# Residual and output rows of four neighbouring tokens per partition, and every fourth column of z held by TensorE

## The chip, the core and the metric

The kernel runs on one core of one Trainium2 chip. The metric is the device time of one execution in microseconds (us), smaller is better. TensorE does the matmuls into PSUM, VectorE (DVE in the profile), ScalarE (ACT) and GpSimd (POOL) the element-wise work, and SyncE (SP) issues every DMA.

## What is computed

Input x is 32 batches of 512 tokens of 256 features, in float32. A state-space block and then a quantised linear layer are added to it:

```python
u = silu(depthwise_conv(lin(layernorm(x), w1)))          # along the 512 tokens
delta = softplus(lin(u, dl_w, dl_b))
A_cum = cumprod(exp(-delta * lin(u, A_w, A_b)), axis=1)
h = cumsum(lin(u, B_w, B_b) * A_cum, axis=1)             # 512 hidden channels
s = lin(h, C_w, C_b) + lin(u, D_w, D_b)
z = s * silu(lin(s, w2))
x1 = x + s + lin(z, w3)
xn = layernorm(layernorm(x1), eps=1e-3) * ln_gamma + ln_beta
gamma = max(abs(xn))                                     # over all 32 batches
out = x1 + clip(xn * 128 / gamma) @ ternary(weight) * (gamma * beta / 128)
```

The maximum over all batches splits the work in two: x1 of every batch has to be there before the first row of the result can be.

## The kernel before, in words

**First part.** One batch is one step, and three batches are under way at once: step t (function step of each engine) ends the front of batch t, does the hidden channels of batch t-1 and the output side of batch t-2. Features lie in partitions and the 512 tokens in the free dimension, since the convolution and the two running sums go along the tokens. All matmuls are exact float32 in effect: each operand is split in a high and a low part of type float32r (names ending in _hi and _lo), and each product is three matmuls (hi by hi, lo by hi, hi by lo). In these the weights are the held operand (loaded into the array by a weight load, PEld), and 512 tokens stream past.

**Where the tokens turn.** The last product of the block, function mix, is the other way round. For x1 the tokens must lie in partitions, so mix holds 128 tokens of z and streams the 256 columns of w3: the sum lands with tokens in partitions. For each half (two token groups e) it first transposes s_buf into the PSUM bank with four matmuls against the identity (line 477, s_buf held, identity streamed) and then adds twelve matmuls of z by w3 (line 488, z_hi, z_hi, z_lo held). Twice a batch that is 8 and 24 matmuls. Before, the held 128 tokens are neighbours in memory: token group i is tokens 128i to 128i+127, and partition p holds token 128i+p.

**After the turn.** DVE adds the residual (add_residual, line 993: x1 = x_res + bank), takes the layer norm statistics of x1 (line 1002), and the row is stored in a scratch tensor with its two statistics (store_x1, line 336; each row is 258 numbers wide, four of them in a partition). x_res is loaded by load_residual (line 317), which waits only for the add of the batch before. x1 is normalised per partition and its running extremes kept; these don't care which token lies where.

**Second part.** From the scratch tensor x1 comes back (load_x1, line 324), is normalised by ACT (line 707), transposed by PE (line 547), scaled by DVE or ACT (lines 1095 and 722), clipped by DVE (line 1131), split, multiplied by the ternary weights (lines 559 and 560), added to x1 by DVE (line 1141) and stored (store, line 330). Twelve buffers (x1_in) hold rows of x1 and become the output in place; their rows are 258 numbers apart also where they are stored from, 256 of them being output.

**What sets the order.** Everything is written out by hand: each engine runs its own step function in program order, with semaphores between engines. PE's order in a step ends with hidden products of batch t-1 and then mix(t-2, 0), mix(t-2, 1); the next step begins with hidden products of the next batch. SP's order in a step is the residual load, the store of x1, sixteen small DMAs that finish a transposition of x (line 298) and four loads of x (line 287).

Of the kernel before, what the change touches and what calls it, by code (L numbers as in the profile page):

```python
# [23 lines left out]
P = 128  # L24
# [30 lines left out]
def build(nc, x, w1T, w2T, w3T, dlT, AT, BT, CT, DT, ffn_w, columns, gamma_row, beta_row, out):  # L55
    B, L, D = x.shape
# [3 lines left out]
    TT = L // P  # L60
# [1 line left out]
    assert (CD, HD, TT) == (2, 4, 4) and L == 512 and B % 8 == 0 and B >= 24  # L62
    col_at, n_cols = column_layout(D, H)

    x_plain = x.rearrange("b (t p) d -> b p t d", p=P)
    x_v = x.rearrange("b (g t p) d -> b p g t d", g=4, p=32)
    out_v = out.rearrange("b (t p) d -> b p t d", p=P)
    scratch = nc.dram_tensor("x1_scratch", [B, P, TT * XW], F32, kind="Internal").ap()

    with ExitStack() as ctx:  # L70
        def sb(name, shape, dt=F32):
            return ctx.enter_context(nc.sbuf_tensor(name, shape, dt))

        def sem(name):
            return ctx.enter_context(nc.semaphore(name))
# [7 lines left out]
        ident = sb("ident", [P, P])  # L83
# [13 lines left out]
        x_in = sb("x_in", [P, 2, TT, D])  # L97
        x_res_row = sb("x_res", [P, TT * XW])
        x_res = x_res_row[:, 0:TT * D].rearrange("p (t d) -> p t d", t=TT)
# [20 lines left out]
        s_buf = sb("s_buf", [P, CD, L])  # L120
# [28 lines left out]
        def batch_at(s):  # L149

            return s if s < KEPT else B - 2 + s - KEPT if s < KEPT + 2 else s - 2
# [22 lines left out]
        d_x = [sem(f"d_x{r}") for r in range(2)]  # L174
# [3 lines left out]
        d_res = sem("d_res")  # L178
        d_xT = [sem(f"d_xT{r}") for r in range(2)]
        v_xT = sem("v_xT")  # L180
        d_w = {n: sem(f"d_w_{n}") for n, _, _ in NAMES}
        d_wf, d_cols, d_rows = sem("d_wf"), sem("d_cols"), sem("d_rows")
        g_const = sem("g_const")
# [24 lines left out]
        def wait(eng, s, value):  # L208

            if isinstance(value, int) and value <= 0:  # L210
                return
            eng.wait_ge(s, value)

        def nth(n, r, slots):

            return 16 // slots * (n - r) + 16
# [5 lines left out]
        def moved(n, r):  # L222

            return P * (n + r)
# [6 lines left out]
        def absent(n):  # L231

            return isinstance(n, int) and not 0 <= n < B
# [4 lines left out]
        def last(n):  # L238

            return isinstance(n, int) and n == B - 1  # L240
# [39 lines left out]
        @block.sync  # L280
        def _(sp):
            def load_x(n, r):

                wait(sp, a_xn, n - 1)
                wait(sp, d_xT[r], moved(n - 2, r))
                for g in range(4):
                    sp.dma_start(x_in[32 * g:32 * g + 32, r, :, :],
                                 x_v[bass.ds(n, 1), :, g].rearrange("o p t d -> (o p) t d")).then_inc(d_x[r], 16)

            def move_x(n, r):  # L290

                if absent(n):
                    return
                sp.wait_ge(v_xT, n)
                groups = x_in[:, r, :, :].rearrange("p t d -> p (t d)").rearrange("p (c j l) -> p c j l", c=CD, j=4)
                for j in range(4):
                    for g in range(4):
                        sp.dma_start(xnT[32 * j:32 * j + 32, :, g * P:(g + 1) * P],
                                     groups[32 * g:32 * g + 32, :, j, :]).then_inc(d_xT[r], 16)

            for g in range(4):
                sp.dma_start(x_in[32 * g:32 * g + 32, 0, :, :], x_plain[0, 32 * g:32 * g + 32]).then_inc(d_x[0], 16)
            w_dram = {"w1": w1T, "dl": dlT, "A": AT, "B": BT, "C": CT, "D": DT, "w2": w2T, "w3": w3T}
            for name, _, _ in NAMES:
                sp.dma_start(raw[name], w_dram[name].rearrange("(k p) o -> p k o", p=P)).then_inc(d_w[name], 16)
                if name == "w1":
                    sp.dma_start(cols[:, :], columns).then_inc(d_cols, 16)
                    load_x(1, 1)
            sp.dma_start(raw_ffn[:, :, 0:D], ffn_w.rearrange("(k p) o -> p k o", p=P)).then_inc(d_wf, 16)
            sp.dma_start(g_row[:, :], gamma_row.partition_broadcast(P)).then_inc(d_rows, 16)  # L310
            sp.dma_start(b_row[:, :], beta_row.partition_broadcast(P)).then_inc(d_rows, 16)

            def load_residual(n):
                if absent(n):
                    return
                wait(sp, v_x1, 2 * n)
                sp.dma_start(x_res[:, :, :], x_plain[bass.ds(n, 1)].rearrange("o p t d -> (o p) t d")).then_inc(d_res, 16)

            def load_x1(s):
                n, r = batch_at(s), s % R1  # L320
                if s >= R1:
                    sp.wait_ge(d_out[r], 16 * (s // R1))
                sp.wait_ge(d_store[n % 2], nth(n, n % 2, 2))
                sp.dma_start(x1_in[r].rearrange("p t d -> p (t d)"),
                             scratch[bass.ds(n, 1)].rearrange("o p f -> (o p) f")).then_inc(d_x1[r], 16)

            def store(s):
                n, r = batch_at(s), s % R1
                sp.wait_ge(q_fin, 2 * s + 2)
                sp.dma_start(out_v[bass.ds(n, 1)].rearrange("o p t d -> (o p) t d"), x1_in[r][:, :, 0:D]).then_inc(d_out[r], 16)  # L330

            def store_x1(n, r):
                if absent(n) or (isinstance(n, int) and n >= B - 2):
                    return
                sp.wait_ge(g_x1stat, n + 1)
                sp.dma_start(scratch[bass.ds(n, 1)].rearrange("o p f -> (o p) f"),
                             x1[:, r, :, :].rearrange("p t d -> p (t d)")).then_inc(d_store[r], 16)

            def step(t, u):
                load_residual(t - 2)  # L340
                store_x1(t - 3, 1 - u)
                if not absent(t + 1) and not (isinstance(t, int) and t == -1):
                    move_x(t + 1, 1 - u)
                if not absent(t + 3):
                    load_x(t + 3, 1 - u)

            step(-1, 1)
            for t in range(B + 2):
                step(t, t % 2)
                if last(t):  # L350
                    load_x1(0)
                    sp.wait_ge(v_xnlo, CD * B)
                    load_x1(1)

            sp.wait_ge(g_hlo, HD * B)
            sp.wait_ge(a_hhi, HD * B)
            for s in range(2, KEPT):
                load_x1(s)
            sp.wait_ge(v_x1, 2 * B)
            load_x1(8)  # L360
            sp.wait_ge(v_reduced, 2)
            load_x1(9)
            load_x1(10)
            sp.wait_ge(q_T, CD * (KEPT + 2))
            load_x1(11)
            for s in range(B):
                store(s)
                if s >= 1 and s + R1 - 1 < B:
                    load_x1(s + R1 - 1)
            for r in range(R1):  # L370
                sp.wait_ge(d_out[r], 16 * len(range(r, B, R1)))
# [3 lines left out]
        def _(pe):  # L375
# [88 lines left out]
            def mix(n, half):  # L464

                if absent(n):
                    return
                if half == 0:
                    pe.wait_ge(a_s, CD * n + CD)
                if absent(n + 2):  # L470
                    pe.wait_ge(a_gate, CD * n + half + 1)
                else:
                    pe.wait_ge(v_conv, CD * (n + 2) + half + 1)

                for e in range(2):
                    for k in range(CD):
                        pe.matmul(mb[:, half, e * D + k * P:e * D + (k + 1) * P],
                                  s_buf[:, k, (2 * half + e) * P:(2 * half + e + 1) * P], ident[:, :],
                                  is_transpose=True, start=(e == 0 and k == 0), stop=True, skip_group_check=True)
                for k in range(CD):  # L480
                    if half == 0:
                        pe.wait_ge(a_zhi, CD * n + k + 1)
                        pe.wait_ge(g_zlo, CD * n + k + 1)
                    for e in range(2):
                        acc = mb[:, half, e * D:(e + 1) * D]
                        tok = slice((2 * half + e) * P, (2 * half + e + 1) * P)
                        for z, w in ((z_hi, w_hi), (z_hi, w_lo), (z_lo, w_hi)):
                            done = pe.matmul(acc, z[:, k, tok], w["w3"][:, k, :], start=False, stop=True,
                                             skip_group_check=True)
                done.then_inc(p_mix, 1)  # L490
# [774 lines left out]
```

## Time and profile before

| what | value |
|---|---|
| median of 3 runs | 1299.88 us (1299.14 to 1300.19) |
| the profiled execution, its own time | 1298.69 us |
| its span in the profile | 1296.9 us |
| DVE busy | 1254.2 us, 97% |
| PE busy | 1215.7 us, 94% |
| PE weight loads busy | 1012.5 us, 78% |
| ACT, POOL busy | 937.3 us (72%), 540.6 us (42%) |
| DMA queues | 103680 packets, 102.02 MB, 26% of 16 DMA engines |

The profile gives busy times of one execution; its span leaves out 1.8 us that lie around it in that execution's own time. Busy of PE is a model of pipelined matmuls whose shown durations overlap: how fast PE goes is read from the distance between the starts of neighbouring matmuls. A weight load overlaps the matmuls before it in the same way. In a row, the tile names behind the arrow are the streamed operand and then the held one.

### The profile page before, as it was taken

The page shows a single profiled execution, that of the slowest core. Times are in us where ns is not written, and L with a number is a line of the kernel's source. Part 1 is how long each engine was busy: PE and PEld are TensorE (multiplying, and loading weights), DVE is VectorE, ACT ScalarE, POOL GpSimd, SP SyncE. Part 2 cuts the span into 40 slices and gives each one's busy share as a digit, 9 for nine tenths or more (in the row PEclk, how much of TensorE's full clock was granted, in tenths as well). Part 3 has the DMA queues.
Part 4 walks back from the last instruction along what each step waited for, and adds up shares of the span by engine and source line. Part 5 has one row for each costly group of instructions (what it writes and reads, how often), then busy time and mean ns, then how long its engine had stood idle before and what let it go on. Part 6 is the DMA issues. An engine that isn't in the chain of part 4 may idle for free. (4 is left out here: it accounts for less than half of the span.)

```text
span 1296.9 us, 20059 instructions
## 1 busy us (share of the span) xinstructions
PE 1215.7 (94%) x6029; PEld 1012.5 (78%) x6029; DVE 1254.2 (97%) x2031; ACT 937.3 (72%) x1560; POOL 540.6 (42%) x520
## 2 busy tenths in 40 slices
PE   3899999999999999999999999999999999967776
PEld 2688888888888888888888888888888888757775
DVE  6989999999999999999999999999999999979998
ACT  5667777777777777777777777777777776657884
POOL 1234434434443444334433434444444433326666
PEclk8899999999999999999999999999999999988999
DMA  6212122222212222212112212212222111134884
GB/s 174 70 33 66 50 62 62 62 61 62 65 49 65 65 65 65 65 50 63 53 60 62 61 62 61 64 53 61 65 65 65 49 46 53 39 125 160 281 261 162
DMA packets 103718, 102.47 MB, mean 79 GB/s; under 512 B 12288, under 2 KB 95232, under 8 KB 103680
## 3 DMA queue, kind: packets, MB, share of 16 engines
q1 hardware_dynamic: 103680, 102.02, 26.0%
q8 instruction: 17, 0.28, 0.1%
q14 instruction: 21, 0.17, 0.0%
HBM read 53.09 MB, written 32.63 MB: 66 GB/s over the span
## 5 line engine op out<-in xcount | busy, mean ns | idle before, releaser
L1201 POOL TENSOR_TENSOR h_lo<-temps,h_hi 128x512 fp32r<-128x512 f32 x128 | 216.5, 1701 | 229.1 <-ACT h_hi L616 229.1
L1209 POOL TENSOR_TENSOR z_lo<-z_buf,z_hi 128x512 fp32r<-128x512 f32 x64 | 82.0, 1300 | 226.9 <-ACT z_hi L683 226.9
L896 DVE TENSOR_TENSOR_SCAN temps<-temps 128x512 f32<-128x512 f32 x128 | 165.7, 1295 | 0.1
L916 DVE TENSOR_TENSOR_SCAN temps<-temps 128x512 f32<-128x512 f32 x128 | 154.8, 1209 | 0.0
L608 ACT ACTIVATE temps<-temps 128x512 f32<-128x512 f32 x128 | 80.6, 630 | 62.3 <-DVE temps L896 59.4
L602 ACT ACTIVATE temps<-temps 128x512 f32<-128x512 f32 x128 | 77.0, 627 | 63.9 <-DVE temps L871 63.7
L384 PE MATMUL hidden_banks<-xs_hi,dl_hi 128*128 128x512 f32 x256 | 102.2, 399 | 12.6 <-DVE xs_lo L972 11.0
L1187 POOL TENSOR_SCALAR x_tmp<-x_mv 128x4 f32<-128x4 f32 x32 | 27.4, 856 | 201.0 <-DVE x_mv L1012 201.0
L450 PE MATMUL misc_banks<-h_hi,C_hi 128*128 128x512 f32 x256 | 103.5, 404 | 5.5 <-POOL h_lo L1201 5.5
L616 ACT ACTIVATE h_hi<-temps 128x512 fp32r<-128x512 f32 x128 | 77.0, 624 | 36.3 <-DVE temps L916 36.3
L386 PE MATMUL hidden_banks<-xs_hi,dl_lo 128*128 128x512 f32 x256 | 102.2, 399 | 0.0
L386 PE MATMUL hidden_banks<-xs_hi,A_lo 128*128 128x512 f32 x256 | 102.2, 399 | 0.0
L385 PE MATMUL hidden_banks<-xs_lo,dl_hi 128*128 128x512 f32 x256 | 102.1, 399 | 0.0
L385 PE MATMUL hidden_banks<-xs_lo,A_hi 128*128 128x512 f32 x256 | 102.0, 398 | 0.0
L452 PE MATMUL misc_banks<-h_hi,C_lo 128*128 128x512 f32 x256 | 101.5, 396 | 0.0
L384 PE MATMUL hidden_banks<-xs_hi,A_hi 128*128 128x512 f32 x256 | 101.5, 396 | 0.0
L451 PE MATMUL misc_banks<-h_lo,C_hi 128*128 128x512 f32 x256 | 101.3, 396 | 0.0
L386 PE MATMUL hidden_banks<-xs_hi,B_lo 128*128 128x512 f32 x256 | 101.0, 395 | 0.0
L385 PE MATMUL hidden_banks<-xs_lo,B_hi 128*128 128x512 f32 x256 | 100.7, 393 | 0.0
L384 PE MATMUL hidden_banks<-xs_hi,B_hi 128*128 128x512 f32 x256 | 100.0, 391 | 0.0
L908 DVE SCALAR_TENSOR_TENSOR temps<-hidden_banks,cols,temps 128x512 f32<-128x512 f32 x128 | 94.5, 738 | 1.3 <-issue 0.6
L888 DVE SCALAR_TENSOR_TENSOR temps<-hidden_banks,cols,temps 128x512 f32<-128x512 f32 x128 | 94.2, 736 | 0.0
(205 smaller groups left out, 3820.8 us busy)
## 6 DMA issues: line engine op xcount, KB each, us to landing
x_in<-x SPq DMA_DIRECT2D x128, 128.0 KB, 2.6
x_res<-x SPq DMA_DIRECT2D x32, 512.0 KB, 3.5
xn<-x_in SPq DMA_DIRECT2D x496, 32.0 KB, 1.9
x_scratch<-x SPq DMA_DIRECT2D x30, 516.0 KB, 2.7
temps<-x_scratch SPq DMA_DIRECT2D x12, 516.0 KB, 4.9
out<-temps SPq DMA_DIRECT2D x12, 512.0 KB, 4.0
out<-x SPq DMA_DIRECT2D x6, 512.0 KB, 3.2
runs<-x_scratch SPq DMA_DIRECT2D x4, 516.0 KB, 4.5
```

The source lines that it names most:

```text
L384: pe.matmul(bank, hi, x_hi[:, k, :], start=(k == 0), stop=False)
L385: pe.matmul(bank, hi, x_lo[:, k, :], start=False, stop=False)
L386: done = pe.matmul(bank, lo, x_hi[:, k, :], start=False, stop=(last and k == kt - 1))
L450: pe.matmul(mb[:, m, :], hi, h_hi[:, r, k, :], start=False, stop=False)
L451: pe.matmul(mb[:, m, :], hi, h_lo[:, r, k, :], start=False, stop=False)
L452: done = pe.matmul(mb[:, m, :], lo, h_hi[:, r, k, :], start=False, stop=(k == HD - 1))
L888: dve.scalar_tensor_tensor(out=delta[:, j % 2, :], in0=hb[:, 3 * (j % 2) + 1, :], scalar=col("A_b", j), in1=delta[:, j % 2, :], op0=ALU.ad ...
L896: dve.tensor_tensor_scan(out=cumul[:, j % 2, :], data0=delta[:, j % 2, :], data1=delta[:, j % 2, :], initial=0.0, op0=ALU.add, op1=ALU.byp ...
L908: dve.scalar_tensor_tensor(out=gated[:, j % 2, :], in0=hb[:, 3 * (j % 2) + 2, :], scalar=col("B_b", j), in1=cumul[:, j % 2, :], op0=ALU.ad ...
L916: dve.tensor_tensor_scan(out=hsum[:, j % 2, :], data0=gated[:, j % 2, :], data1=gated[:, j % 2, :], initial=0.0, op0=ALU.add, op1=ALU.bypa ...
L1201: pool.tensor_tensor(h_lo[:, r, j, :], hsum[:, j % 2, :], h_hi[:, r, j, :].bitcast(F32), ALU.subtract).then_inc(g_hlo, 1)
L1209: pool.tensor_tensor(z_lo[:, m, :], z_buf[:, m, :], z_hi[:, m, :].bitcast(F32), ALU.subtract).then_inc(g_zlo, 1)
```

## The change

x1's four tokens in a partition are no longer p, 128+p, 256+p and 384+p but 4p to 4p+3. The residual load reads them as one run of 4 KB in a partition, and the output is written to a run of 4 KB. For the tokens to arrive so, mix takes as its held operand every fourth column of s_buf, z_hi and z_lo, starting at column 2*half + e. The step between the 128 held columns is then 16 bytes and not 4. Nothing else in the program is altered; the scratch tensor keeps its shape, and the first load of x keeps the old order of tokens, under the name x_tiles.

```diff
-    x_plain = x.rearrange("b (t p) d -> b p t d", p=P)
+    x_tiles = x.rearrange("b (t p) d -> b p t d", p=P)
+    x_rows = x.rearrange("b (p t) d -> b p t d", p=P)
     x_v = x.rearrange("b (g t p) d -> b p g t d", g=4, p=32)
-    out_v = out.rearrange("b (t p) d -> b p t d", p=P)
+    out_v = out.rearrange("b (p t) d -> b p t d", p=P)
...
-                sp.dma_start(x_in[32 * g:32 * g + 32, 0, :, :], x_plain[0, 32 * g:32 * g + 32]).then_inc(d_x[0], 16)
+                sp.dma_start(x_in[32 * g:32 * g + 32, 0, :, :], x_tiles[0, 32 * g:32 * g + 32]).then_inc(d_x[0], 16)
...
-                sp.dma_start(x_res[:, :, :], x_plain[bass.ds(n, 1)].rearrange("o p t d -> (o p) t d")).then_inc(d_res, 16)
+                sp.dma_start(x_res[:, :, :], x_rows[bass.ds(n, 1)].rearrange("o p t d -> (o p) t d")).then_inc(d_res, 16)
...
                         pe.matmul(mb[:, half, e * D + k * P:e * D + (k + 1) * P],
-                                  s_buf[:, k, (2 * half + e) * P:(2 * half + e + 1) * P], ident[:, :],
+                                  s_buf[:, k, 2 * half + e:L:TT], ident[:, :],
                                   is_transpose=True, start=(e == 0 and k == 0), stop=True, skip_group_check=True)
...
-                        tok = slice((2 * half + e) * P, (2 * half + e + 1) * P)
+                        tok = slice(2 * half + e, L, TT)
                         for z, w in ((z_hi, w_hi), (z_hi, w_lo), (z_lo, w_hi)):
                             done = pe.matmul(acc, z[:, k, tok], w["w3"][:, k, :], start=False, stop=True,
```

No instruction moves on any engine. What the change does to SP's DMAs shows in the form of the residual load, in the order of SP's instructions at the fourth step of the first part, before:

```order
L317 DMA x_res<-x 128x4x256
L336 DMA x_scratch<-x 128x1032
L298 DMA xn<-x_in 32x2x128 x16
L287 DMA x_in<-x 32x4x256 x4
```

and after it:

```order
L318 DMA x_res<-x 128x1024
L337 DMA x_scratch<-x 128x1032
L299 DMA xn<-x_in 32x2x128 x16
L288 DMA x_in<-x 32x4x256 x4
```

The load of x_res is now one run of 1024 numbers in each of 128 partitions where it was four of 256; the DMAs around it are as before, and so is their order.

## Rows read from the trace of the kernel before

**Rows 1.** The page's busy times: engine, busy us, share of the span, instructions.
```profile
PE 1215.7 (94%) x6029; PEld 1012.5 (78%) x6029; DVE 1254.2 (97%) x2031; ACT 937.3 (72%) x1560; POOL 540.6 (42%) x520
```
**Rows 2.** Busy us by stretch: length, engines, PE clock, DMA share; two steps, then the second part.
```profile
504.60:539.28 34.68, 34.45 (x168) 28.42 (x166) 34.68 (x58) 25.53 (x43) 14.38 (x14) 1.00 0.21 61
539.28:573.95 34.67, 34.46 (x168) 28.42 (x166) 34.67 (x58) 25.52 (x43) 14.37 (x14) 1.00 0.21 61
...
1184.00:1288.00 104.00, 78.32 (x628) 72.80 (x628) 104.00 (x148) 85.11 (x161) 70.80 (x56) 1.00 0.77 252
```
**Rows 3.** Timeline of PE over mix, half 0: start, duration, what.
```profile
504.25 0.60 PE L477 MATMUL misc_banks<-ident,s_buf 128*128 128x128 f32 x4
504.60 0.36 PE L488 MATMUL misc_banks<-w_hi,z_hi 128*128 128x256 f32 x1
504.80 0.28 PE L488 MATMUL misc_banks<-w_lo,z_hi 128*128 128x256 f32 x1
...
505.98 0.28 PE L488 MATMUL misc_banks<-w_hi,z_lo 128*128 128x256 f32 x1
506.10 0.60 PE L477 MATMUL misc_banks<-ident,s_buf 128*128 128x128 f32 x4
...
507.84 0.28 PE L488 MATMUL misc_banks<-w_hi,z_lo 128*128 128x256 f32 x1
507.95 0.40 PE L384 MATMUL hidden_banks<-xs_hi,dl_hi 128*128 128x512 f32 x1
```
**Rows 4.** Timeline of PE: the only wait of that step.
```profile
517.98 0.40 PE L451 MATMUL misc_banks<-h_lo,C_hi 128*128 128x512 f32 x1
518.22 0.39 PE L452 MATMUL misc_banks<-h_hi,C_lo 128*128 128x512 f32 x1
518.83 0.47 PE L450 MATMUL misc_banks<-h_hi,C_hi 128*128 128x512 f32 x1 [0.23 <-POOL h_lo L1201]
```
**Rows 5.** Groups by line, weight loads: busy us, mean ns, idle before.
```profile
L488 PEld LDWEIGHTS misc_banks<-w_hi,z_lo 128*128 128x128 f32 x256 | 49.1, 192 | 0.0
L477 PEld LDWEIGHTS misc_banks<-ident,s_buf 128*128 128x128 f32 x256 | 31.1, 141 | 4.3
```
**Rows 6.** Groups by line, DVE: a reduction of runs 1 KB apart, and unbroken reads.
```profile
L938 DVE TENSOR_REDUCE ext<-runs 128x256 f32<-128x1024 f32 x2 | 3.8, 1911 | 0.0
L840 DVE TENSOR_REDUCE scal<-s_buf 128x1 f32<-128x512 f32 x1 | 0.7, 686 | 0.9 <-DMA s_buf<-ffn_w 0.9
```
**Rows 7.** Timeline of DVE: the two residual adds of that batch.
```profile
507.63 0.66 DVE L993 TENSOR_TENSOR x<-x_res,misc_banks 128x512 f32<-128x512 f32 x1
512.18 0.66 DVE L993 TENSOR_TENSOR x<-x_res,misc_banks 128x512 f32<-128x512 f32 x1
```
**Rows 8.** Timeline of SP: the issue of the next residual load.
```profile
512.87 0.39 SPq L317 DMA_DIRECT2D x_res<-x  x1
```
**Rows 9.** DMA issues: count, KB each, median us to landing.
```profile
x_res<-x SPq DMA_DIRECT2D x32, 512.0 KB, 3.5
x_scratch<-x SPq DMA_DIRECT2D x30, 516.0 KB, 2.7
...
out<-x SPq DMA_DIRECT2D x6, 512.0 KB, 3.2
```
**Rows 10.** Waits of SP's queue: us in total, times, longest.
```profile
SPq L324 <- DMA out<-x_extra: 4.0, 1, 4.0
SPq L324 <- DMA out<-temps: 3.4, 5, 1.7
...
SPq L371 <- DMA out<-x: 2.5, 1, 2.5
```
**Rows 11.** Groups by line from 1190 us: ACT's normalisation of loaded rows.
```profile
L707 ACT ACTIVATE x_in<-temps 128x256 f32<-128x256 f32 x32 | 16.5, 590 | 0.0
```
**Rows 12.** Timeline of PE: two neighbouring matmuls of 512 columns.
```profile
502.18 0.39 PE L384 MATMUL hidden_banks<-xs_hi,B_hi 128*128 128x512 f32 x1
502.41 0.39 PE L385 MATMUL hidden_banks<-xs_lo,B_hi 128*128 128x512 f32 x1
```

## The prediction

> **What bounds the kernel now.** I read the busy times first [rows 1]: DVE at 97% and PE at 94% both stand near the whole span, so neither can be called free without looking at a step. The windows of two steps of the first part [rows 2] settle which leads: a step takes 34.68 and 34.67 us, DVE is busy in all of it, and PE in 34.45 and 34.46 us at a granted clock of 1.00, which is 2.4 GHz. DVE sets the pace, and PE is right behind it. How far behind is read from PE's timeline, where the starts of neighbours count, not the overlapping durations. In one step there is a single wait [rows 4]: a matmul starts 0.61 us after its neighbour where the pair before stands 0.24 us apart, so some 0.37 to 0.4 us. I take **0.4 us as PE's slack in a step**. Nothing that costs PE less than that in a batch shows in the time; nearly all that costs it more does, 32 times.
>
> In the second part DVE is busy for 104.00 of 104.00 us, PE for 78.32, and the DMA engines for 0.77 of it [rows 2]. DVE leads there by itself.
>
> **The change, part by part.**
>
> *The residual load* (512 KB, 32 times). Its runs grow from 1 KB to 4 KB on both sides. It lands in 3.5 us after issue, and the store of x1 to the scratch tensor, which has one run of 4128 bytes in a partition, in 2.7 us [rows 9], so it may land up to 0.8 us earlier. It is issued at 512.87 us [rows 8] for an add that comes a step after the one at 507.63 [rows 7], at about 542.3. Some 29 us cover it: worth 0. If that cover were gone it would cost its landing of 3.5 us.
>
> *The output* (512 KB, 32 times). The runs are 4 KB in the output tensor, but the rows in the buffers stay 258 numbers apart, so pieces of 1 KB on the inner side remain, and I expect the same packets. The last store is waited for with 2.5 us at the end [rows 10]. By the two kinds of store [rows 9], 3.2 against 2.7 us, it could gain 0.5 us at best; for a loss I allow the same. I take 0. SP's queue also waits 4.0 and 3.4 us for a store to land before it reloads a buffer [rows 10]. ACT, which reads the reloaded rows, shows 0.0 us idle before that work [rows 11], so this is covered too: 0.
>
> *The held operand* (8 loads of s_buf and 24 of z in a batch). This is the part with a price. First what the block costs now [rows 3]. Half 0 of mix runs from 504.25 to 506.10, 1.85 us. From 504.80 to 505.98 there are ten distances of 118 ns between z matmuls; twelve at that pace are 1.42 us, and 0.43 us is left for the four transposes, 108 ns each. So now every held block of 128 columns is loaded beside the matmul before it, in at most 108 to 118 ns. The loads are shown as 192 and 141 ns long [rows 5], longer than the pace, so these durations contain a latency that overlaps, and say little on how long the read itself blocks the next load. The trace does not show whether the read takes nearly all of the 108 ns or much less, nor any held operand with a step between its columns. Both ends must come from other rows.
>
> Lower end: the read costs no more than it now does, or has room. Cost 0.
> Upper end: the only instruction of this kernel that reads numbers each far from the last is a DVE reduction [rows 6]. It takes 1911 ns for 1024 numbers, 1.87 ns each; an unbroken reduction takes 686 ns for 512, 1.34 ns each, a ratio of 1.39. If a held column costs what a number costs there, 128 of them take 239 ns. If only the ratio carries over to a full 108 ns, it is 150 ns. The middle of 150 and 239 is 195 ns. I take it when I take a penalty at all: no row is nearer to one than to the other.
>
> With 195 ns a load, the loads set PE's pace in mix:
> - 24 of z: 24 x (195 - 118) = 1.85 us a batch
> - 8 of s_buf: 8 x (195 - 108) = 0.70 us
> - together 2.55 us, of which PE's slack of 0.4 us hides a part: 2.15 us a batch
> - x 32 batches = 69 us
>
> At 150 ns the same sum is 24 x 32 + 8 x 42 = 1.10 us, less 0.4, x 32 = 23 us. At 239 ns it is 2.90 + 1.05 = 3.95, less 0.4, x 32 = 114 us.
>
> A single batch's delay is no trouble to DVE: the adds stand at 507.63 and 512.18 [rows 7], and mix's halves end at about 506.3 and 508.1 [rows 3], 1.3 and 4 us ahead. It is the repeated load on PE that counts. What is late next are PE's hidden products of the following step, and DVE then waits for them. PE's wait of [rows 4] disappears.
>
> DVE's rows [rows 6] show that numbers 1 KB apart cost 1.39 times as much as neighbours there. The Trainium skill (Advanced Engine Details and Errata, SBUF Cachelines) says that this memory is read in lines of 16 bytes and that an access needs at least two hits on a line to hide its latency; the step of 16 bytes made here gives one hit, so by this rule the change is charged for every held column. As an estimate, a doubling from 108 to 216 ns would make the sum 24 x 98 + 8 x 108 ns = 3.2 us a batch, less 0.4, or 90 us in all, where my value from the rows makes it 69.
>
> **Sum.** Against the profiled execution's own 1298.69 us (its span of 1296.9 and 1.8 us around it, 1.2 us below the median of the runs shown): 1298.7 + 69 = **1368 us**, with 1322 and 1413 at the two ends of the penalty.
>
> **The rivals.**
>
> *The reads have room* (no change). Streamed operands are float32 numbers too, and 512 of them go by in 0.23 us [rows 12], 0.45 ns each. If that is what PE's way to the memory can do, a load of 128 now needs 57 ns of its 108, and even at twice the price, 115 ns, it stays within the 118 ns of a z matmul and costs the transposes 8 x 7 ns, 0.06 us a batch: inside the slack. The point from which it fails is a load of 128 ns, where 24 x 10 + 8 x 20 ns fill the slack of 0.4 us. Time 1298.7 us. For it: the measured rate of the streamed side. Against it: the held side is another read with its own rate, shown by no row; the transposes stream only 128 columns, a quarter of 512, and yet take 108 ns and not 57, so something in them is slower than streaming, and the load is a candidate.
>
> *The stores are worth something after all* (faster). If runs of 4 KB in the output let stores land so much sooner that the waits for reloading shrink to nothing and ACT and DVE were in truth held by them, the most to be had is 4.0 + 3.4 us of waits and 0.5 us at the end [rows 9, 10]: 1298.7 - 7.9 = 1290.8 us. It needs at least a third of that to be seen. Against it: ACT idles 0.0 us before the loaded rows [rows 11] and DVE is busy in all of the window [rows 2].
>
> *The output isn't what it is said to be*: if the inner side keeps 1 KB pieces, only the residual load has larger packets. The time is the same as in the other cases, since both are hidden.
>
> **How the numbers follow.** About 0.2% (2.6 us) is what a measurement of this kernel can tell from no change. The penalty that reaches PE's pace, my forecast, gets 0.52: a broken read costs more on the one engine where the trace has one. The reads with room get 0.40, for the fast streamed side. Stores that pay get 0.08, against two rows. Slower is 0.52, same 0.40, faster 0.08. The likeliest case gives 1368 us, with 1322 to 1413 as its own range. The range over all must hold the unchanged time as well, so it goes from 1297 to 1400: it leaves out the faster case and the last part of the upper end, 0.1 or so together.
>
> **What would show it.** If the forecast is right, the starts of z matmuls in mix stand 150 to 239 ns apart (118 now), a half of mix takes 2.4 to 3.8 us (1.85 now), a step 35.4 to 38.2 us (34.67 now), DVE has idle time with PE as its releaser, and the idle PE time before line 450 is gone. If the starts stay at 118 ns, the forecast is wrong at its one step, the price of a stepped load, and the time is unchanged. A step that grows while those starts don't would mean something that I haven't named. The residual load should show 128 packets in place of 512 and land in about 2.7 us; stores of the output should land as before.

## The result and the profile after

The changed kernel takes **1370.14 us** (median of 4, 1369.34 to 1370.79) against 1299.51 us (median of 4): ratio 1.0545, 95% interval 1.0532 to 1.0559, 70.6 us slower. The forecast was 1368 us. The total came out well, but in part by luck: its terms missed in opposite directions, as the experiments show.

The profile's page for the changed kernel gives the span, the busy times and the packets:

```profile
span 1368.0 us, 20059 instructions
...
PE 1290.7 (94%) x6029; PEld 1102.2 (81%) x6029; DVE 1257.4 (92%) x2031; ACT 936.8 (68%) x1560; POOL 540.5 (40%) x520
...
DMA packets 91430, 102.47 MB, mean 75 GB/s; under 512 B 12288, under 2 KB 78848, under 8 KB 91392
```

DVE has the same work as in [rows 1], 1257 against 1254 us, in a longer span. PE's busy time grew by 75 us. The windows of two steps of the first part, to be laid beside [rows 2], have the same columns:

```profile
502.13:539.05 36.92, 36.92 (x165) 31.36 (x165) 34.79 (x58) 25.49 (x42) 14.37 (x14) 1.00 0.20 59
539.05:575.97 36.92, 36.92 (x165) 31.36 (x165) 34.80 (x58) 25.49 (x42) 14.38 (x14) 1.00 0.19 57
```

The roles have changed: PE is busy in all of a step of 36.92 us (34.67 before), at the same granted clock of 1.00, and DVE in 34.79 of it. 2.25 us more in a step, 32 times, are 72 us: all of the loss. The timeline of PE over mix shows where they are, against [rows 3]:

```profile
532.49 0.63 PE L478 MATMUL misc_banks<-ident,s_buf 128*128 128x128 f32 x4
532.88 0.47 PE L489 MATMUL misc_banks<-w_hi,z_hi 128*128 128x256 f32 x1
533.19 0.40 PE L489 MATMUL misc_banks<-w_lo,z_hi 128*128 128x256 f32 x1
...
535.52 0.40 PE L489 MATMUL misc_banks<-w_hi,z_lo 128*128 128x256 f32 x1
535.76 0.66 PE L478 MATMUL misc_banks<-ident,s_buf 128*128 128x128 f32 x4
...
538.82 0.40 PE L489 MATMUL misc_banks<-w_hi,z_lo 128*128 128x256 f32 x1
539.05 0.40 PE L385 MATMUL hidden_banks<-xs_hi,dl_hi 128*128 128x512 f32 x1
```

From 533.19 to 535.52 there are ten distances of 233 ns between z matmuls, where there were ten of 118. Half 0 of mix takes 3.27 us and half 1 takes 3.29, against 1.85 each before. Twelve at 233 ns are 2.80 us, which leaves 0.47 to 0.49 us for four transposes: 120 ns each, 12 more than before. The groups of weight loads say the same in their shown durations (mean ns behind the comma), against [rows 5]:

```profile
L489 PEld LDWEIGHTS misc_banks<-w_hi,z_lo 128*128 128x128 f32 x256 | 84.4, 330 | 0.0
...
L478 PEld LDWEIGHTS misc_banks<-ident,s_buf 128*128 128x128 f32 x256 | 38.7, 208 | 2.4
```

DVE now waits. First its longest waits over the whole kernel, then ACT's longest on PE from 300 to 900 us (us in total, times, longest):

```profile
DVE s_lo L925 <- ACT s_buf L672: 45.8, 32, 3.9
DVE s_lo L925 <- ACT s_hi L672: 25.8, 32, 1.9
```

```profile
ACT s_hi L672 <- PE misc_banks L453: 39.2, 16, 2.5
```

DVE waits once each batch for both copies of s that ACT makes (71.6 us together, in a kernel that is 70.6 us slower), and ACT for the state product of PE. So the delay is felt at the split of s, some 12 and 18 us after mix ends at 502.13 us in this trace, and not at the hidden products that I named. Why it shows at this place in DVE's order and not sooner was not tested. PE's own wait of [rows 4] has gone.

The DMA side, to be read against [rows 9]:

```profile
x_res<-x SPq DMA_DIRECT2D x32, 512.0 KB, 3.3
...
x_scratch<-x SPq DMA_DIRECT2D x30, 516.0 KB, 2.6
...
out<-x SPq DMA_DIRECT2D x6, 512.0 KB, 3.4
```

There are 12288 packets fewer, which is 384 for each of 32 residual loads: 128 in place of 512. None is saved by the output, as forecast from its buffers' rows, which stay 258 numbers apart. The load lands 0.2 us earlier, the store not.

### The profile page after: what moved, and what is told of

Read it like the earlier page. It is cut to its first block and busy times, and to the rows that moved or that the text cites. A ratio compares the mean times of both kernels' runs of the same rounds, so it can differ in the third digit from the quotient of the medians.

```text
span 1368.0 us, 20059 instructions
## 1 busy us (share of the span) xinstructions
PE 1290.7 (94%) x6029; PEld 1102.2 (81%) x6029; DVE 1257.4 (92%) x2031; ACT 936.8 (68%) x1560; POOL 540.5 (40%) x520
## 2 busy tenths in 40 slices
DMA packets 91430, 102.47 MB, mean 75 GB/s; under 512 B 12288, under 2 KB 78848, under 8 KB 91392
## 5 line engine op out<-in xcount | busy, mean ns | idle before, releaser
L897 DVE TENSOR_TENSOR_SCAN temps<-temps 128x512 f32<-128x512 f32 x128 | 160.2, 1252 | 0.1
L917 DVE TENSOR_TENSOR_SCAN temps<-temps 128x512 f32<-128x512 f32 x128 | 154.9, 1210 | 0.0
L489 PE MATMUL misc_banks<-w_hi,z_hi 128*128 128x256 f32 x256 | 107.0, 418 | 5.0 <-POOL z_lo L1210 5.0
L925 DVE TENSOR_TENSOR s_lo<-s_buf,s_hi 128x512 fp32r<-128x512 f32 x64 | 44.3, 692 | 71.7 <-ACT s_buf L672 45.8
L489 PE MATMUL misc_banks<-w_hi,z_lo 128*128 128x256 f32 x256 | 101.7, 397 | 0.0
L489 PE MATMUL misc_banks<-w_lo,z_hi 128*128 128x256 f32 x256 | 101.5, 397 | 0.0
```

The costliest lines, as they stand in the source:

```text
L897: dve.tensor_tensor_scan(out=cumul[:, j % 2, :], data0=delta[:, j % 2, :], data1=delta[:, j % 2, :], initial=0.0, op0=ALU.add, op1=ALU.byp ...
L917: dve.tensor_tensor_scan(out=hsum[:, j % 2, :], data0=gated[:, j % 2, :], data1=gated[:, j % 2, :], initial=0.0, op0=ALU.add, op1=ALU.bypa ...
```

## The experiments

The theory after the result: the held z is nearly the whole cost, because a weight load whose held columns lie each in a line of memory of its own takes 233 ns and no longer fits beside a matmul of 256 streamed columns; s_buf, the loads and the stores cost next to nothing. The rivals: that the DMA side gives time back which hides a larger cost; that the loads of s_buf carry the share the prediction gave them; and that the step itself, or the distance, is what is charged. The kernel before was timed beside the experiments at 1299.34, 1298.86 and 1299.85 us.

### The loads and stores alone

The changed kernel, with the held operands put back:

```diff
-                                  s_buf[:, k, 2 * half + e:L:TT], ident[:, :],
+                                  s_buf[:, k, (2 * half + e) * P:(2 * half + e + 1) * P], ident[:, :],
...
-                        tok = slice(2 * half + e, L, TT)
+                        tok = slice((2 * half + e) * P, (2 * half + e + 1) * P)
```

> Only the loads and stores of the change: residual and output rows of four neighbouring tokens, the held operands unbroken as before, so residual and output no longer fit the tokens of the sum. Theory (the DMA side is hidden, the held operand is the whole cost): 1299.5 us, within 0.2% of before, with 12288 packets fewer. Rival (the DMA side gives time back, and hides a part of a larger cost in mix): 1290 to 1296 us.

Measured: 1299.83 us, ratio 1.0004 (0.9995 to 1.0013), with 91430 packets and the residual load landing in 3.3 us. The fewer packets are worth nothing that this can tell (about 1 us). Nothing is given back that could hide a larger cost.

### The held z alone, and the held s_buf alone

Both are edits of the kernel before. First z:

```diff
-                        tok = slice((2 * half + e) * P, (2 * half + e + 1) * P)
+                        tok = slice(2 * half + e, L, TT)
```

> Only z_hi and z_lo are held with every fourth column; s_buf, loads and stores as before (tokens of the two sums no longer match). Theory (the 24 loads of z are nearly all of it): matmuls of z 233 ns apart, mix 2.8 us longer in a batch, 1366 to 1370 us. Rival (as the prediction had it, the eight loads of s_buf carry a quarter): about 1347 us.

Measured: 1367.32 us, ratio 1.0528 (1.0513 to 1.0542). From its PE timeline, the start of mix, three neighbours 240 and 230 ns apart, and the first matmul after mix:

```profile
531.97 0.60 PE L477 MATMUL misc_banks<-ident,s_buf 128*128 128x128 f32 x4
...
532.64 0.40 PE L488 MATMUL misc_banks<-w_lo,z_hi 128*128 128x256 f32 x1
532.88 0.40 PE L488 MATMUL misc_banks<-w_hi,z_lo 128*128 128x256 f32 x1
533.11 0.40 PE L488 MATMUL misc_banks<-w_hi,z_hi 128*128 128x256 f32 x1
...
538.46 0.40 PE L384 MATMUL hidden_banks<-xs_hi,dl_hi 128*128 128x512 f32 x1
```

Then s_buf:

```diff
-                                  s_buf[:, k, (2 * half + e) * P:(2 * half + e + 1) * P], ident[:, :],
+                                  s_buf[:, k, 2 * half + e:L:TT], ident[:, :],
```

> Only s_buf is held with every fourth column; z, loads and stores as before (tokens of the two sums no longer match). Theory (the loads of s_buf still nearly fit beside a transpose: 12 ns each, 0.1 us a batch, inside PE's slack): 1299.5 us, same as before. Rival (the prediction's term of 87 ns each, 0.70 us a batch less 0.4): 1309 us.

Measured: 1298.69 us, ratio 1.0000 (0.9991 to 1.0009). z alone costs 68.0 us of the 70.6, and s_buf by itself nothing that shows. Mix takes 6.49 us with z alone and 6.56 in the changed kernel: 0.07 us a batch, 2.4 us in 32 batches, which is the size of the last 2.6 us, once z has used up the slack. In the run with s_buf alone its weight loads grew as in the changed kernel while those of z did not:

```profile
L488 PEld LDWEIGHTS misc_banks<-w_hi,z_lo 128*128 128x128 f32 x256 | 49.1, 192 | 0.0
L477 PEld LDWEIGHTS misc_banks<-ident,s_buf 128*128 128x128 f32 x256 | 38.6, 207 | 2.4
```

### How the price goes with the step

Two tokens in a partition, so a step of 8 bytes:

```diff
-    x_rows = x.rearrange("b (p t) d -> b p t d", p=P)
+    x_rows = x.rearrange("b (h p e) d -> b p h e d", h=2, p=P)
...
-                                  s_buf[:, k, 2 * half + e:L:TT], ident[:, :],
+                                  s_buf[:, k, 2 * half * P + e:2 * (half + 1) * P:2], ident[:, :],
...
-                        tok = slice(2 * half + e, L, TT)
+                        tok = slice(2 * half * P + e, 2 * (half + 1) * P, 2)
```

> Two neighbouring tokens in a partition instead of four: every second column held (a step of 8 bytes, two columns to a line of 16), residual and output in runs of 2 KB, two stores per batch. Computes all of the reference. Theory (a load is slow where each held column lies in a line of its own): matmuls of z 118 ns apart as before, 1299.5 us. Rival (any step between columns is charged, half as much for half the step): z matmuls about 175 ns apart, 1325 to 1335 us.

Measured: 1300.36 us, ratio 1.0010 (1.0001 to 1.0019), with 96039 packets. PE's timeline and the loads:

```profile
505.32 0.29 PE L490 MATMUL misc_banks<-w_lo,z_hi 128*128 128x256 f32 x1
...
506.52 0.29 PE L490 MATMUL misc_banks<-w_hi,z_lo 128*128 128x256 f32 x1
```

```profile
L490 PEld LDWEIGHTS misc_banks<-w_hi,z_lo 128*128 128x128 f32 x256 | 51.7, 202 | 0.0
...
L479 PEld LDWEIGHTS misc_banks<-ident,s_buf 128*128 128x128 f32 x256 | 38.4, 206 | 2.5
```

Ten distances of 120 ns: 2 more than before. Half the step is not half the price.

Every third column, a step of 12 bytes, on the kernel before:

```diff
-                        tok = slice((2 * half + e) * P, (2 * half + e + 1) * P)
+                        tok = slice(2 * half + e, 2 * half + e + 3 * P, 3)
```

> z held with every third column (a step of 12 bytes: 128 columns lie in 96 lines of 16 bytes, so 1.33 to a line), s_buf, loads and stores as before (the tokens of the sum are not the reference's). Theory of lines (what counts is how often a column follows another in its line): something between, z matmuls 118 to 233 ns apart, nearer to 200: 24 x 80 ns less PE's slack of 0.6 us, x 32: about 1342 us, 1300 to 1367 possible. Rival (a threshold of the step at 16 bytes): 118 ns and 1299.5 us.

Measured: 1327.03 us, ratio 1.0214 (1.0198 to 1.0229).

```profile
518.17 0.34 PE L488 MATMUL misc_banks<-w_lo,z_hi 128*128 128x256 f32 x1
...
519.90 0.34 PE L488 MATMUL misc_banks<-w_hi,z_lo 128*128 128x256 f32 x1
520.08 0.60 PE L477 MATMUL misc_banks<-ident,s_buf 128*128 128x128 f32 x4
```

Ten distances of 173 ns. In half 1 of the same mix the ten take 1.80 us, 180 ns each:

```profile
520.70 0.34 PE L488 MATMUL misc_banks<-w_lo,z_hi 128*128 128x256 f32 x1
...
522.50 0.34 PE L488 MATMUL misc_banks<-w_hi,z_lo 128*128 128x256 f32 x1
```

The threshold at 16 bytes is out. My 200 ns and 1342 us were too high.

Every eighth column over both feature blocks of z, a step of 32 bytes, on the kernel before:

```diff
-                        pe.wait_ge(a_zhi, CD * n + k + 1)
-                        pe.wait_ge(g_zlo, CD * n + k + 1)
+                        pe.wait_ge(a_zhi, CD * n + CD)
+                        pe.wait_ge(g_zlo, CD * n + CD)
...
-                            done = pe.matmul(acc, z[:, k, tok], w["w3"][:, k, :], start=False, stop=True,
+                            done = pe.matmul(acc, z.rearrange("p c l -> p (c l)")[:, 4 * k + 2 * half + e:CD * L:8], w["w3"][:, k, :], start=False, stop=True,
```

> z held with every eighth column over both feature blocks (a step of 32 bytes, each column in a line of its own, every second line passed over); the first product of mix waits for both blocks of z; sums are not the reference's. Theory of lines: the same 233 ns as at 16 bytes, 1366 to 1370 us. Rival (distance counts): more than 233 ns, 1400 us or above.

Measured: 1374.26 us, ratio 1.0583 (1.0567 to 1.0599).

```profile
534.28 0.41 PE L488 MATMUL misc_banks<-w_lo,z_hi 128*128 128x256 f32 x1
...
536.69 0.40 PE L488 MATMUL misc_banks<-w_hi,z_lo 128*128 128x256 f32 x1
```

241 ns, for twice the distance. In one table (shown load: the mean duration of a load of z_lo):

| step of the held z | lines of 16 bytes per load | starts apart | shown load |
|---|---|---|---|
| 4 bytes | 32 | 118 ns (stream) | 192 ns |
| 8 bytes | 64 | 120 ns | 202 ns |
| 12 bytes | 96 | 173 ns (half 0), 180 ns (half 1) | 265 ns |
| 16 bytes | 128 | 233 ns | 330 ns |
| 32 bytes | 128 | 241 ns | 337 ns |

At 16 bytes a line costs 233 / 128 = 1.82 ns. 96 lines at that price are 175 ns (173 and 180 measured), and 64 are 117 ns, about the length of the stream beside it (120 measured), so that run only says that such a load costs no more. The table fits this: the load of z is priced, to some 3%, by the lines of 16 bytes it touches, and beside 256 streamed columns the matmul takes the longer of load and stream. The 7 ns between the halves at 12 bytes, and the 8 ns more for every second line passed over, are not in this rule and stay open. The Trainium skill (Advanced Engine Details and Errata, SBUF Cachelines) gives this memory lines of 16 bytes and asks for at least two hits on a line to absorb its latency. For z these runs agree, at 120 ns for two hits and 233 for one. The loads of s_buf behave otherwise: the shown duration grew from 141 to 206 ns already at the step of 8 bytes and no further at 16 (208), and the transposes from 109 to 120 ns apart at both. They differ from those of z in type (float32, not float32r), in being transposes and in the 128 columns streamed beside them, and no run parts these three.

### Does a longer stream hide it?

The kernel before, with stepped weights in all hidden products, each load beside 512 streamed columns:

```diff
-                    hi = w_hi[name][:, k, m * P:(m + 1) * P]
-                    lo = w_lo[name][:, k, m * P:(m + 1) * P]
+                    at = slice(m, 4 * P, 4) if name in ("dl", "A", "B") else slice(m * P, (m + 1) * P)
+                    hi = w_hi[name][:, k, at]
+                    lo = w_lo[name][:, k, at]
```

> The kernel before, with the weights dl, A and B held with every fourth column in all 72 hidden matmuls of a batch, behind 512 streamed columns each (hidden channels come in another order than their biases, so the result is not the reference's). Theory (a pair takes the longer of its load, 233 ns, and its stream, 229 to 233 ns): starts 229 to 234 ns apart as before, at most 0.3 us a batch, inside PE's slack: 1299.5 us. Rival (a stepped load adds its 115 ns to any matmul): 72 x 115 ns less 0.6 us, x 32: about 1545 us.

Measured: 1308.98 us, ratio 1.0079 (1.0064 to 1.0094). The time is neither of the two, and far nearer to the theory's 1299.5 than to 1545:

```profile
505.02 0.40 PE L387 MATMUL hidden_banks<-xs_hi,A_lo 128*128 128x512 f32 x1
505.25 0.41 PE L385 MATMUL hidden_banks<-xs_hi,A_hi 128*128 128x512 f32 x1
505.50 0.40 PE L386 MATMUL hidden_banks<-xs_lo,A_hi 128*128 128x512 f32 x1
505.73 0.41 PE L387 MATMUL hidden_banks<-xs_hi,A_lo 128*128 128x512 f32 x1
```

The starts are some 240 ns apart, not the 229 to 234 that I expected; beside unstepped weights of the same kind they are 230 in the changed kernel. That is 10 ns a matmul, where a load that adds its 115 ns to any matmul would show 115: most of the load hides behind the longer stream. 72 times 10 ns, less the 0.59 us of slack found below, give 0.13 us a batch; a step grew by 0.28 us, 9 of the 10.1 us lost. The matmuls near the stepped ones slowed by some ns too, and why the pair takes 240 ns here, and not the 233 of z, isn't shown.

### How much PE has to spare in a step

The kernel before, with z_lo alone stepped:

```diff
-                            done = pe.matmul(acc, z[:, k, tok], w["w3"][:, k, :], start=False, stop=True,
+                            done = pe.matmul(acc, z[:, k, 2 * half + e:L:TT] if z is z_lo else z[:, k, tok], w["w3"][:, k, :], start=False, stop=True,
```

> The kernel before with only z_lo held with every fourth column: 8 stepped loads a batch in place of 24 (tokens of the low part no longer match). Theory (each stepped load adds 115 ns to its matmul, and PE has 0.55 us of slack in a step): 8 x 115 ns = 0.92 us a batch, less 0.55, x 32 = 12 us: 1311 us. Rival (the slack is the 0.4 us of the prediction): 0.52 x 32 = 17 us: 1316 us. Rival (single stepped loads hide in the reserve that unstepped ones leave): 1299.5 us.

Measured: 1311.48 us, ratio 1.0088 (1.0074 to 1.0102), as the theory's 1311 and not the 1316 or 1299.5 of the rivals. Each stepped load is charged by itself:

```profile
511.38 0.28 PE L488 MATMUL misc_banks<-w_lo,z_hi 128*128 128x256 f32 x1
511.49 0.40 PE L488 MATMUL misc_banks<-w_hi,z_lo 128*128 128x256 f32 x1
511.73 0.28 PE L488 MATMUL misc_banks<-w_hi,z_hi 128*128 128x256 f32 x1
511.85 0.28 PE L488 MATMUL misc_banks<-w_lo,z_hi 128*128 128x256 f32 x1
```

The matmul of z_lo takes 0.24 us to the next start in these rows, its neighbours 0.12. How much of it PE can take in is read best from the steady steps. This table has the means over 20 steps of the first part, from the starts in each trace; mix is the time from its first transpose to the first matmul behind it:

| run | mix, us | step, us | mix longer by | step longer by | taken in |
|---|---|---|---|---|---|
| before | 3.70 | 34.66 | | | |
| z_lo alone | 4.63 | 35.00 | 0.93 | 0.34 | 0.59 |
| z, step of 12 bytes | 5.12 | 35.49 | 1.42 | 0.83 | 0.59 |
| z alone, 16 bytes | 6.49 | 36.85 | 2.78 | 2.19 | 0.59 |
| the changed kernel | 6.56 | 36.93 | 2.86 | 2.27 | 0.59 |
| z, step of 32 bytes | 6.67 | 37.03 | 2.96 | 2.37 | 0.60 |

PE's slack is 0.59 us in a step, in all five. Of it 0.44 us are the wait of [rows 4]. The start behind that wait is late by 0.37 us, and the next one, in the kernel before at 519.14, follows after 0.31 us and not 0.23:

```profile
519.14 0.39 PE L451 MATMUL misc_banks<-h_lo,C_hi 128*128 128x512 f32 x1
```

The other 0.14 us lie in the 36 matmuls after mix, which take 8.40 us before (233 ns apart) and 8.26 in the changed kernel (229 ns apart). What slowed them wasn't tested.

### Putting z in order before PE holds it

The changed kernel, with ACT and POOL writing z_hi and z_lo so that the held columns are neighbours:

```diff
-                        tok = slice(2 * half + e, L, TT)
+                        tok = slice((2 * half + e) * P, (2 * half + e + 1) * P)
...
-                act.activation(z_hi[:, m, :], z_buf[:, m, :], ACT.Copy).then_inc(a_zhi, 1)
+                act.activation(z_hi[:, m, :].rearrange("p (t q) -> p q t", t=TT), z_buf[:, m, :].rearrange("p (q t) -> p q t", t=TT), ACT.Copy).then_inc(a_zhi, 1)
...
-                pool.tensor_tensor(z_lo[:, m, :], z_buf[:, m, :], z_hi[:, m, :].bitcast(F32), ALU.subtract).then_inc(g_zlo, 1)
+                pool.tensor_tensor(z_lo[:, m, :].rearrange("p (t q) -> p q t", t=TT), z_buf[:, m, :].rearrange("p (q t) -> p q t", t=TT),
+                                   z_hi[:, m, :].bitcast(F32).rearrange("p (t q) -> p q t", t=TT), ALU.subtract).then_inc(g_zlo, 1)
```

> The changed kernel, but the tokens of z are put in order where z is split: ACT writes z_hi and POOL writes z_lo with token 4p+t at column 128t+p, so that TensorE holds unbroken columns; s_buf is still held with every fourth. Computes all of the reference. Theory (only the held z costs time, and ACT and POOL are below 75% busy): z matmuls 118 ns apart, 1299.5 us, within 0.3% of before. Rival (the stepped writes of ACT and POOL make z late for mix, and PE waits there): two writes of ACT and two of POOL up to twice as long, 0.6 to 3 us a batch: 1310 to 1390 us.

Measured: 1321.92 us, ratio 1.0181 (1.0167 to 1.0195). PE is free of the price (z matmuls 115 to 118 ns apart), and 23 us are lost in a place that neither side named. The time lies in the rival's range, but PE waited for z only twice in the whole kernel, and not in each batch. ACT's and DVE's timelines of one step, and DVE's longest wait:

```profile
508.45 1.15 ACT L684 ACTIVATE z_hi<-z_buf 128x512 fp32r<-128x512 f32 x1 [2.20 <-DVE z_buf L983]
509.39 0.73 ACT L647 ACTIVATE xs<-misc_banks,cols 128x512 f32<-128x512 f32 x1
510.02 1.21 ACT L684 ACTIVATE z_hi<-z_buf 128x512 fp32r<-128x512 f32 x1
510.97 0.73 ACT L647 ACTIVATE xs<-misc_banks,cols 128x512 f32<-128x512 f32 x1
```

```profile
511.73 0.75 DVE L959 SCALAR_TENSOR_TENSOR xs<-misc_banks,cols,xs 128x511 f32<-128x511 f32 x1 [0.74 <-ACT xs L647]
```

```profile
DVE xs L959 <- ACT xs L647: 24.5, 33, 0.8
```

The second centre tap of the convolution (ACT line 647, at 510.97) stands in ACT's order behind a z_hi that now takes 1.15 us, and DVE, which sets the pace, waits 0.74 us for it in each batch: 0.74 x 32 = 24 us. So I moved the second z_hi:

```diff
                 centre_tap(t, 0)
-                z_hi_of(t - 2, 1)
                 centre_tap(t, 1)
+                z_hi_of(t - 2, 1)
```

> The kernel that puts z's tokens in order on ACT and POOL, with the second z_hi after both centre taps on ACT instead of between them. Computes all of the reference. Theory (what was lost there is DVE's wait of 0.74 us a batch for the second centre tap, which came behind a z_hi of 1.15 us): that wait goes, 1299 to 1301 us. Rival (the longer writes of ACT and POOL cost in another place, z_lo too late for mix): PE waits before the z matmuls, 1305 us or above.

Measured: 1299.11 us, ratio 0.9996 (0.9987 to 1.0005).

```profile
500.00 1.15 ACT L684 ACTIVATE z_hi<-z_buf 128x512 fp32r<-128x512 f32 x1 [2.20 <-DVE z_buf L983]
500.95 1.40 ACT L647 ACTIVATE xs<-misc_banks,cols 128x512 f32<-128x512 f32 x2
502.24 1.14 ACT L684 ACTIVATE z_hi<-z_buf 128x512 fp32r<-128x512 f32 x1
```

```profile
501.81 1.39 DVE L959 SCALAR_TENSOR_TENSOR xs<-misc_banks,cols,xs 128x511 f32<-128x511 f32 x2
```

DVE's two adds behind the taps then run without a gap. This kernel has the token order, the residual load and the output of the change, and the time of the kernel before: a complete repair, but no gain. A step takes 34.59 us (34.66 before), with DVE busy for 97% of the span in both.

## Why the prediction came out as it did

- **What bounds the kernel**: right. DVE led, PE stood right behind it, and a cost on PE showed in the first part, every batch: a step grew from 34.67 to 36.92 us.
- **The loads and stores worth 0**: right, by the run with them alone (1.0004). The residual load lands in 3.3 us, not in the 2.7 I named, so the row of the scratch store was a poor measure of it. The output kept its packets, as said.
- **The held z, 24 x 77 ns = 1.85 us a batch**: right in kind, mis-sized. It measures 24 x 115 = 2.76 us, or 2.78 by the whole of mix. The middle of two ends, 195 ns, stood for a load of 233 ns. The upper end, 239 ns, from the DVE reduction's 1.87 ns a number [rows 6], was nearly the truth at 1.82 ns a line. That the two agree so well is a coincidence as far as these runs tell.
- **The held s_buf, 8 x 87 ns = 0.70 us a batch**: mis-sized the other way. The transposes stand 12 ns further apart, and the whole of mix grew by 0.04 us with s_buf alone and by 0.07 us beside the stepped z. I took one price for all 32 loads, though [rows 5] shows two kinds, 192 and 141 ns long.
- **PE's slack of 0.4 us**: mis-sized. It is 0.59 us. I counted the late start behind the wait of [rows 4], but not the one after it, nor that 36 matmuls ran slower than they had to.
- **The sum**: 1.85 + 0.70 - 0.40 = 2.15 us a batch was forecast; 2.78 + 0.07 - 0.59 = 2.26 is measured. The first term was 0.93 us short, the second 0.63 too long and the third 0.19 short. That the total came within 2.2 us is due to this cancelling, and so luck: with the true price of z alone in place of mine, the same sum would have given 1397 us.
- **Where DVE would wait**: missed. It waits for the two halves of s by way of ACT, not for the hidden products.
- **The rival that the reads have room** fell at its own mark, a load of 128 ns: it takes 233. The rate of the streamed operand, 0.45 ns a number, did not carry over to the held one here.

## What to carry to other kernels

A layout that is kinder to DMA is worth only what DMA costs on the path, here nothing, and whoever has to read across it pays. For a held float32r operand count the 16-byte lines that 128 columns touch: two columns to a line were free beside 256 streamed ones (120 ns against 118), one to a line took 233 ns, and what of a load is not covered by its stream was charged on each matmul (115 ns beside 256 columns, 10 beside 512). If an order must change, let an engine with slack write it, and look at what stands behind that write in its queue: a copy on ACT that was 0.5 us longer cost DVE 0.74 us a batch until one line was moved.

## What the runs showed of the hardware that was not expected

- Where the stream doesn't cover it, the load of a held float32r operand of 128 columns costs some 1.82 ns a line of 16 bytes: 173 to 180 ns at 96 lines and 233 at 128, 241 when every second line is passed over. At 64 lines the matmuls stand 120 ns apart, 2 ns more than unbroken.
- The held s_buf (float32, transposed) behaves otherwise: 141 ns shown when unbroken, 206 at a step of 8 bytes, 208 at 16, and only 12 ns of it between the transposes. Whether the type, the transpose or the short stream makes the difference is open.
- ACT's copy of 512 numbers takes 1.15 us when its writes are 512 bytes apart, nearly twice the 0.63 us of an unbroken one; POOL's subtraction grew from 1.30 to 1.61 us, with one read and the write 512 bytes apart.
